# Four-layer graph network on one core: the store of the running sums in each message pass, cut into four parts and gated

**Trace summary.** How to read it: one execution, slowest core, us unless ns; L and a number is a source line. 1 busy time by engine, 2 the same in 40 slices (tenths; PEclk the granted TensorE clock), 3 DMA queues, 4 the chain that set the end, 5 groups by cost and what they waited for, 6 DMA issues and landing times. The chain is left out here.

```text
span 7344.6 us, 25269 instructions
## 1 busy us (share of the span) xinstructions
PE 865.0 (12%) x3542; PEld 549.6 (7%) x3542; DVE 3834.7 (52%) x7789; ACT 676.7 (9%) x1577; POOL 5103.9 (69%) x5196
## 2 busy tenths in 40 slices
PE   7511100000000000000026770000000001000000
PEld 5510100000000000000013330000000001000000
DVE  8999940123444444344335667778443345444446
ACT  1013310000000010000014540000000002000002
POOL 0047777777777767777776777777777777777775
PEclk9998555555555555555558995555555555555555
DMA  3063000202333333333336984332333322333332
GB/s 55 1 229 139 2 11 2 42 15 76 111 109 108 109 100 114 104 104 104 106 95 215 329 327 142 117 117 79 104 104 107 107 88 63 103 102 97 102 96 74
DMA packets 333486, 772.31 MB, mean 105 GB/s; under 512 B 122859, under 2 KB 136225, under 8 KB 313737
## 3 DMA queue, kind: packets, MB, share of 16 engines
q0 software_dynamic: 166800, 284.15, 16.1%
q1 hardware_dynamic: 148308, 375.54, 14.6%
q10 hardware_dynamic: 18210, 111.02, 3.9%
HBM read 358.18 MB, written 412.16 MB: 105 GB/s over the span
## 5 line engine op out<-in xcount | busy, mean ns | idle before, releaser
L756 POOL DMA_INDIRECT l3z_rows<-table,l3z_idx x784 | 804.4, 1026 | 249.4 <-issue 238.6
L2364 POOL DMA_INDIRECT l2s_krow<-table_k,l2s_idx x784 | 778.8, 993 | 264.4 <-issue 261.0
L1894 POOL DMA_INDIRECT first_sj<-scores,first_atdst x784 | 775.5, 989 | 250.4 <-issue 250.4
L907 POOL DMA_INDIRECT l2z_rows<-proj,l2z_idx x784 | 765.6, 977 | 250.5 <-issue 238.6
L907 POOL DMA_INDIRECT l0z_rows<-table,l0z_idx x784 | 743.6, 948 | 249.4 <-issue 238.3
L907 POOL DMA_INDIRECT l1z_rows<-table,l1z_idx x784 | 739.8, 944 | 247.7 <-issue 238.6
L2319 PE MATMUL l2s_bank<-l2o_wr,l2s_fed 128*128 128x512 f32 x800 | 385.7, 639 | 118.0 <-ACT l2s_fed L2343 101.4
L590 POOL DMA_INDIRECT spread_s<-first_rows,first_sostarti x50 | 55.0, 1100 | 447.1 <-POOLq L59 432.1
L939 DVE TENSOR_TENSOR l1z_msg<-l1z_rows,l1z_factors 128x1024 f32<-128x1024 f32 (+1 forms) x50 | 60.0, 1200 | 553.9 <-DMA l1z_rows<-table,l1z_idx 553.9
L2301 DVE SCALAR_TENSOR_TENSOR l2s_qrow<-l2s_qrow,g_dokeep,l2s_zrow 128x82 f32<-128x82 f32 x1568 | 345.5, 299 | 6.7 <-DMA l2s_qrow<-table_q,l2s_first 6.1
L939 DVE TENSOR_TENSOR l2z_msg<-l2z_rows,l2z_factors 128x1024 f32<-128x1024 f32 (+1 forms) x50 | 60.0, 1200 | 512.2 <-DMA l2z_rows<-proj,l2z_idx 511.7
(11 more groups left out here) (566 smaller groups left out, 4300.6 us busy)
## 6 DMA issues: line engine op xcount, KB each, us to landing
proj<-l2s_proj ACTq DMA_DIRECT2D x100, 1024.0 KB
spread_q<-prep_zero SPq DMA_DIRECT2D x98, 656.0 KB
l2s_zrow<-spread_q SPq DMA_DIRECT2D x98, 656.0 KB
prefix<-l3z_acc SPq DMA_DIRECT2D x48, 1040.0 KB
prefix<-l0z_acc SPq DMA_DIRECT2D x48, 1024.0 KB
prefix<-l1z_acc SPq DMA_DIRECT2D x48, 1024.0 KB, 4.4
prefix<-l2z_acc SPq DMA_DIRECT2D x48, 1024.0 KB, 4.6
first_sj<-scores,first_atdst POOLq DMA_INDIRECT x784, 2.3
```

The costliest lines, as they stand in the source:

```text
L756: nc.gpsimd.indirect_dma_start(out=rows[:, k % RING, u, :], out_offset=None, in_=table, in_offset=bass.IndirectOffsetOnAxis(ap=idx[:, lo + ...
L907: nc.gpsimd.indirect_dma_start(out=rows[:, k % RING, c * (hi - lo) + u, :], out_offset=None, in_=table, in_offset=bass.IndirectOffsetOnAxi ...
L1894: nc.gpsimd.indirect_dma_start(out=sj[:, j, :], out_offset=None, in_=g.scores0, in_offset=bass.IndirectOffsetOnAxis(ap=at_dst[:, j:j + 1], ...
L2364: nc.gpsimd.indirect_dma_start(out=krow[:, h, u, :], out_offset=None, in_=g.table_k, in_offset=bass.IndirectOffsetOnAxis(ap=idx[:, h, u:u ...
```

**Starting point.**

| | us |
|---|---|
| median of three runs (lowest, highest) | 7345.35 (7343.88, 7355.92) |
| the profiled execution's own time | 7346.59 |
| span of its records | 7344.6 |
| GpSimd (POOL) busy | 5103.9 (69%) |
| VectorE (DVE) busy | 3834.7 (52%) |
| ScalarE (ACT) busy | 676.7 (9%) |
| TensorE (PE) busy | 865.0 (12%) |

**Task.**

```python
msg = alpha[:, :, None] * xh[row]            # layer 0: softmax share x source row
out = segment_sum(msg, col, num_segments=n)
msg = edge_weight[:, None] * x[src]          # layer 1
agg = segment_sum(msg, dst, num_segments=N)
msg = proj[src, edge_type] * attn_mean[:, None]   # layer 2: a row per node and edge type
out = segment_sum(msg, dst, num_segments=n_nodes) + bias
out = segment_sum(h[src] * alpha[:, None], dst, num_segments=n) + bias   # layer 3: online softmax
x = _layernorm(x + layer(x))                 # after every layer
```

**Change tried.** In both pass functions the store of a batch becomes four DMAs, each with its own count on the store's semaphore, and each ring slot's landing semaphore becomes four, one for each quarter of the rows. `sum_messages` stores four columns at a time, `sum_strands` one strand at a time. A part other than the first is issued only once the corresponding quarter of the rows of the batch two further on has landed; VectorE waits for all quarters of rows and all parts of the store.

```diff
@@ sum_messages
+PART = 4
-        got = [s.sem(f"got{r}") for r in range(RING)]
+        got = [[s.sem(f"got{r}_{q}") for q in range(WIDTH // PART)] for r in range(RING)]
-        def landed(k):
-            return 16 * sum(hi - lo for lo, hi in BATCHES[k % RING:k + 1:RING])
+        def landed(k, q):
+            return 16 * PART * sum(hi - lo > q * PART for lo, hi in BATCHES[k % RING:k + 1:RING])
...
-                    eng.wait_ge(got[k % RING], landed(k))
+                    for q in range((hi - lo) // PART):
+                        eng.wait_ge(got[k % RING][q], landed(k, q))
                     if k >= ACCS:
-                        eng.wait_ge(stored[c], (k // ACCS) * 16)
+                        eng.wait_ge(stored[c], 16 * sum((b - a) // PART for a, b in BATCHES[c:k:ACCS]))
...
-                    sp.wait_ge(summed, hi)
-                    sp.dma_start(out[:, lo * wide:hi * wide], acc[:, k % ACCS, 0:hi - lo].rearrange("p u f -> p (u f)")).then_inc(stored[k % ACCS], 16)
+                    for q in range((hi - lo) // PART):
+                        if q and k + 2 < len(BATCHES) and BATCHES[k + 2][1] - BATCHES[k + 2][0] >= q * PART:
+                            sp.wait_ge(got[(k + 2) % RING][q - 1], landed(k + 2, q - 1))
+                        sp.wait_ge(summed, lo + (q + 1) * PART)
+                        sp.dma_start(out[:, (lo + q * PART) * wide:(lo + (q + 1) * PART) * wide],
+                                     acc[:, k % ACCS, q * PART:(q + 1) * PART].rearrange("p u f -> p (u f)")).then_inc(stored[k % ACCS], 16)
@@ sum_strands
-        got = [s.sem(f"got{r}") for r in range(RING)]
+        got = [[s.sem(f"got{r}_{u}") for u in range(ABREAST)] for r in range(RING)]
+        def landed(k, u):
+            return 16 * STRANDS * sum(b - a > u for a, b in TURNS[k % RING:k + 1:RING])
...
                     sp.wait_ge(summed, hi)
-                    sp.dma_start(out[:, :, lo * D:hi * D], sums(k).rearrange("p c u f -> p c (u f)")).then_inc(stored[k % ACCS], 16)
+                    for c in range(STRANDS):
+                        step = c * (TURNS[k + 2][1] - TURNS[k + 2][0]) // STRANDS if k + 2 < len(TURNS) else 0
+                        if step:
+                            sp.wait_ge(got[(k + 2) % RING][step - 1], landed(k + 2, step - 1))
+                        sp.dma_start(out[:, c, lo * D:hi * D], sums(k)[:, c].rearrange("p u f -> p (u f)")).then_inc(stored[k % ACCS], 16)
```

More of the change, by code:

```diff
@@ L756, in _ @@
                         nc.gpsimd.indirect_dma_start(out=rows[:, k % RING, u, :], out_offset=None, in_=table,
-                                                     in_offset=bass.IndirectOffsetOnAxis(ap=idx[:, lo + u:lo + u + 1], axis=0)).then_inc(got[k % RING], 16)
+                                                     in_offset=bass.IndirectOffsetOnAxis(ap=idx[:, lo + u:lo + u + 1], axis=0)).then_inc(got[k % RING][u // PART], 16)
             @block.sync
@@ L762, in _ @@
                 for k, (lo, hi) in enumerate(BATCHES):
-                    sp.wait_ge(summed, hi)
-                    sp.dma_start(out[:, lo * wide:hi * wide], acc[:, k % ACCS, 0:hi - lo].rearrange("p u f -> p (u f)")).then_inc(stored[k % ACCS], 16)
+                    for q in range((hi - lo) // PART):
[4 more added lines that the diff above has]
+                                     acc[:, k % ACCS, q * PART:(q + 1) * PART].rearrange("p u f -> p (u f)")).then_inc(stored[k % ACCS], 16)
                 for r in range(ACCS):
-                    sp.wait_ge(stored[r], 16 * len(range(r, len(BATCHES), ACCS)))
+                    sp.wait_ge(stored[r], 16 * sum((hi - lo) // PART for lo, hi in BATCHES[r::ACCS]))
 class Online3:
@@ L870, in _ @@
                     aside.on_vector(eng, chain, k)
-                    eng.wait_ge(got[k % RING], 16 * STRANDS * sum(b - a for a, b in TURNS[k % RING:k + 1:RING]))
+                    for u in range(hi - lo):
+                        eng.wait_ge(got[k % RING][u], landed(k, u))
                     if k >= ACCS:
-                        eng.wait_ge(stored[k % ACCS], (k // ACCS) * 16)
+                        eng.wait_ge(stored[k % ACCS], (k // ACCS) * 16 * STRANDS)
                     if lo:
@@ L907, in _ @@
                             nc.gpsimd.indirect_dma_start(out=rows[:, k % RING, c * (hi - lo) + u, :], out_offset=None, in_=table,
-                                                         in_offset=bass.IndirectOffsetOnAxis(ap=idx[:, j:j + 1], axis=0)).then_inc(got[k % RING], 16)
+                                                         in_offset=bass.IndirectOffsetOnAxis(ap=idx[:, j:j + 1], axis=0)).then_inc(got[k % RING][u], 16)
             @block.sync
@@ L914, in _ @@
                     sp.wait_ge(summed, hi)
-                    sp.dma_start(out[:, :, lo * D:hi * D], sums(k).rearrange("p c u f -> p c (u f)")).then_inc(stored[k % ACCS], 16)
+                    for c in range(STRANDS):
[3 more added lines that the diff above has]
+                        sp.dma_start(out[:, c, lo * D:hi * D], sums(k)[:, c].rearrange("p u f -> p (u f)")).then_inc(stored[k % ACCS], 16)
                 for r in range(ACCS):
-                    sp.wait_ge(stored[r], 16 * len(range(r, len(TURNS), ACCS)))
+                    sp.wait_ge(stored[r], 16 * STRANDS * len(range(r, len(TURNS), ACCS)))
 class Weighed:
```

**After the run.** New time over old: 1.0028, so close to no change.

The changed kernel takes 7369.07 us (median of 28 runs, 7360.31 to 7379.34); the kernel before took 7347.79 us in 28 runs beside it (7337.76 to 7358.96). The ratio is 1.0028, 95% interval 1.0022 to 1.0034: slower by about 21 us. The profiled execution took 7373.65 us, with a span of 7371.6 us.

What follows compares the result with a forecast made beforehand. GpSimd's back-to-back row fetches were taken to set the four message passes. Pass tails gave 3 - 1 + 1.5, about +3.5 us on 7345.35: 7349 us expected, range 7342 to 7358, within 0.2% at 0.86.

Steps and rivals of the forecast that it cites:

- GpSimd's fetches set the passes; cutting the stores takes nothing from them: Four message passes: 784 back-to-back GpSimd fetches per pass set the span; storing in quarters takes nothing from the steady part.
- the only way to faster: Third pass: stores would have to be slowing fetches now; only there was an excess left untraced; chance of faster 0.05.
- A held-back store can delay VectorE a little, and its slack of over 10 us per batch absorbs that.: VectorE in each batch: waiting for a held-back store delays it a little, absorbed by over 10 us of slack.
- The tail of the fourth pass: Fourth pass's end: third-last batch's store waits for the last rows, about +3 us; smaller last store gives back under 1.
- The other passes' ends: Ends of the three other passes: last store becomes four issues, more semaphores are handled; an estimated +0.5 us each.
- The way to slower: All four passes: each additional store part stretches one fetch by 0.11 us, 64 us in all, 7410 us; slower 0.09.

**Why the prediction was wrong.**

The kernel became 0.28% slower, 7369.07 against 7347.79 us, outside the predicted 7342 to 7358; a change within 0.2% had been given 86%.

The main cause of the slowdown is the order of VectorE's waits, not the stores. The change replaced one wait for the rows of a batch (16 columns, one GpSimd fetch each) by four, one per quarter, and they were built in reverse, so that two more wait instructions stood behind the one that is fulfilled last. VectorE began each batch about 0.25 us later. In the fourth pass its product of rows and weights keeps one GpSimd fetch per batch waiting, and that fetch ended 0.81 to 0.83 us after the product did in every full batch; so each 0.25 us by which the product came later lengthened a fetch by 0.25 us, on the engine that sets the pass. Shown by runs: the four waits alone, on the kernel before with its whole stores, took that pass's fetches from 804.4 to 815.5 us (changed kernel 817.1) and made the kernel 0.14% slower (0.05 to 0.23); turning the order of the waits round in the changed kernel took the pass from 1054.8 to 1043.0 us and the ratio from 1.0028 to 1.0005. A second, smaller cause is the gating of the store's parts on landed rows, which delays the ends of the passes: taking the gates out shortened the four ends by 4.9 us.

**GpSimd's fetches set the passes; cutting the stores takes nothing from them.** Right, and it adds nothing to them either. With the stores in four parts but the waits in the other order and no gates the kernel took 7344.08 us, against 7344.93 for the kernel before; the second pass's fetches were at 739.7 us in the changed kernel, 739.8 before. Nor was there anything to gain in the third pass, the only way to faster that had been named: 765.6 us before, 764.5 after.

**"A held-back store can delay VectorE a little, and its slack of over 10 us per batch absorbs that."** This is the step that failed, twice over. It looks for a delay from the store alone; the delay in every batch came from the waits on the rows, which had no term in the sum. And slack does not absorb it: VectorE's idle time says only that VectorE isn't late for its own next batch. Its product acts on the fetch issued beside it, and how long it holds that fetch up hangs on where it falls between two fetches. The row for this was at hand, a fetch of 2.19 us under a product of 2.29 us, and was used only to clear the store of the blame. Each batch's product is set off by the landing of its last row, about 2.5 us after that row's fetch, so any delay in between moves the product against the beat in all 48 full batches alike: 48 x 0.25 = 12 us, in a pass where VectorE waits 560 us.

**The tail of the fourth pass: +3 us less 1.** Right in mechanism and nearly in size. Two parts of the third-last batch's store wait for the last rows, and VectorE waits for them: it begins the last batch 2.8 us later after the last fetch (5.49 instead of 2.65), and the smaller last store gives back 0.5 us (3.72 instead of 4.21 us from the last sums to the first fetch from `prefix`). From the last fetch to the end it is 135.3 us instead of 132.7; without the gates, and with the waits turned round, it was 132.0. A smaller piece was overlooked: in the half batch before the last the store delays the product as well, and the fetch beside it takes 1.62 us where it had taken 1.05 (+0.6 us).

**The other passes' ends: +0.5 us each, for more issues and semaphores.** Less than half of what came, and the cause named was not the main one. From a pass's last fetch to the first one from `prefix`, for which all stores must have landed, it is 1.1, 1.1 and 1.3 us longer than before. With the waits turned round it is 0.7 to 1.0 us longer; with the gates taken out as well, the stores still in four parts, only 0.1 to 0.3. So most of it is the gates. Over all four passes taking them out shortened these stretches by 4.9 us. The medians (7350.37 with gates, 7344.08 without) agree, but their intervals overlap.

**The way to slower: every store part stretches a fetch by 0.11 us.** It ended slower, but not by this. The fourth pass has 50 such slightly stretched fetches before and 49 after, with 196 stores instead of 50. They don't follow the stores.

**Why the second pass is spared.** Its product also starts later (0.26 us after a fetch's issue instead of 0.01, in the batch around 3021 us of both traces), and no fetch is longer for it. There the weights lie in PSUM, in the fourth pass in SBUF (the two on-chip memories; the rows lie in SBUF in both). With the fourth pass's weights moved to PSUM, waits and gates left as changed, the kernel took 7295.12 us and the pass 983.4 us, with fetches of 745.7 us. The Trainium skill, "SBUF — State Buffer", section "Who interferes with whom", states that a VectorE instruction with two SBUF inputs contends with a GpSimd instruction that reads SBUF, and one with at most one SBUF input, outside VectorE's two-port modes, does not. Both halves agree with this case, where a fetch takes its row numbers from an SBUF tile: 2.1 to 2.7 us for the fetch beside the full batch's product with two, 0.94 beside the one with one.

**Range and chances.** 86% for "within 0.2%" was overconfident. The sum had one unpriced group, the waits, on an instruction whose timing was known to touch the bottleneck. Of the changed execution's +27 us of span, the fourth pass (12.7) and the four ends (5.9) make about 19; most of the rest lies in stages that the change leaves alone and goes both ways. Ahead of the first pass there are +17.5 us, 10 of them in a gather where one fetch took 7.7 us (one of 9.2 us appears there without the gates too), and between the second pass's end and the third pass -8.8. These are single executions, and what they differ by there was not followed up.

**What to carry to other kernels.**

An engine with slack can still cost time, if its instruction holds up one of the engine that sets the pace: ask when it falls against that engine's work, not only for its idle time. When one wait becomes several, look in the built program at which stands last; the one that is fulfilled last should be on the instruction itself. A transfer that is gated on the last rows lands late where the last batch needs its buffer: 4.9 us here, over four passes. And where a VectorE product slows GpSimd's fetches, one of its operands can go to PSUM: here that took the coupling away and was worth some 74 us, where the whole slowdown was 21.

**What the runs showed of the hardware that was not expected.**

- The fetch caught by a product with two SBUF inputs always ended 0.81 to 0.83 us after the product's end (every full batch of the traces before and after and of the three with other waits), whether it had been issued 0.4 or 1.0 us into the product; an undisturbed one takes 0.94 us in all. That looks as if it did its first 0.13 us and then stood until the product was over (an estimate from 0.94 - 0.81; no trace shows the inside of a fetch). A fetch issued before the product began passed it unharmed: the one at 6618.83 us of the trace before took 0.95 us, with the product from 6619.17 on, and none of the 49 such fetches there took longer. None was issued less than 0.2 us before a product, so what happens closer to it stays open.
- Two wait instructions that are already fulfilled, and the wait on the instruction behind them, cost VectorE about 0.25 us: in the median it starts 2.83 us after the last fetch's issue, against 2.57 before, and 0.29 us after the last landing, against 0.02. With the same waits in the other order it is 0.02 again.
